# Grouping stage of a graph kernel: one-hots of the source number made on ACT from distances, ranks summed ahead of degrees, scatter places released in parts

## The chip, the cores and the metric

The kernel runs on one core of a Trainium2 chip. The metric is device microseconds from the start to the end of one execution. The core has five engines that run side by side, each through its own instructions in order: TensorE (PE), VectorE (DVE), ScalarE (ACT), GpSimd (POOL) and SyncE (SP, which here issues transfers). They wait for each other through semaphores. The times before are two runs, 14136.74 and 14141.55 us, with a median of 14139.15 us.

## The reference

The input is a graph of 12,500 nodes with 16 features and 400,000 edges sorted by destination. A node number is split into a window (number / 128, 98 windows) and a place within 128 nodes.

```python
def reference(x, src, dst, edge_attr_16, edge_type_90, ...):
    x = _layernorm(x + _L0_gnn_ref(x, src, dst, ...), axis=-1)    # four graph convolutions
    x = _layernorm(x + _L1_gnn_ref(x, edge_attr_16, ..., src, dst, edge_type_90), axis=-1)
    return x

# one convolution of _L0_gnn_ref:
    n = update_fn(nodes)
    n = n * jax.lax.rsqrt(jnp.maximum(sender_deg, 1.0))[:, None]
    n = jax.ops.segment_sum(n[senders], receivers, num_segments=num_nodes)
    n = n * jax.lax.rsqrt(jnp.maximum(receiver_deg, 1.0))[:, None]
# _L1_gnn_ref: a message h[src] @ W_rel[rel_type] * e for each edge, summed by dst
```

## The kernel before, in words

The kernel makes edge records (to about 330 us), groups the edges by the window of their source (to about 3,325 us), computes and writes the place of each group (to about 4,150 us), and then runs four convolution layers and the relational layer. The change touches the grouping and the places.

**Grouping** (functions named `batch`, one per engine). The edges lie as 128 partitions by 3,125 columns. A span is 25 columns (`SUP`), a batch is five spans (`BSUP`, 125 columns). There are 25 batches: a loop of 12 trips with two batches each, and one more. In a batch:

- DVE splits source and destination numbers into high and low parts (lines 901 to 909) and compares all pairs of a span's columns (911).
- For each span DVE makes a one-hot of the source's window (`oh_w`, 926; 98 x 25 = 2,450 elements a partition) and one of its number within 128 nodes (`oh_lo`, 929; 128 x 25 = 3,200). In both, the 25 columns are innermost.
- PE sums from `oh_w` the ranks of a span: five matmuls of 490 columns against `before_b` (1412) and five against `ones_b` (1415). They leave five partial sums next to each other, which DVE reduces from PSUM (`read_ranks`, 917). Right behind the ranks of a span, PE adds its sender degrees into `tally`, 25 matmuls of 98 columns, `oh_lo` against `oh_w` (1420). Operands of one column are elements 50 bytes apart.
- DVE sums the pair comparisons (933, 934), waits until all five ranks are read, and makes group bases and values (938 to 959).
- For each span DVE looks up the base of each edge: a product of `oh_w` and the bases (964), and a reduction over the windows (965), whose input has the windows 100 bytes apart.
- After four conversions (966 to 971) DVE makes for each span `oh_p` (976), `oh_s` (978) and `oh_v` (980, three values at once). PE sums them in 25 matmuls of 96 columns (1429). ACT copies the result out of PSUM (1291, 1293). `oh_p` and `oh_v` have two buffers, so DVE's third span waits for PE's first.

**Places.** When the last batch is done, POOL fills a table (715, 717), which SP writes out (581). DVE computes 500 columns of places in five groups of a hundred (1010, 1012, 1013, each 9,800 elements), adjusts all of them (1014 to 1027) and signals once (`s_place`, 1028). Then POOL issues 500 indirect scatters (723), and SP reads the result back (589) when all have landed. DVE's tables for later loops (1034 to 1084) are made while POOL scatters.

`iota_h` is a row of the numbers 0 to 127 in bfloat16. Line 1149, in the later layers, compares it with values that are stored twice side by side, so that both operands are read in pairs. Line 1332 is ACT's activation with a bias per partition in those layers, 1502 and 1517 are PE's matmuls there.

Of the kernel before, what the change touches and what calls it, by code (L numbers as in the profile page):

```python
# [14 lines left out]
P = 128  # L15
# [15 lines left out]
BIG = 8388608.0  # L31
WSHIFT = 65536.0
# [6 lines left out]
def build(nc, x, src, dst, edge_attr, edge_type, W_in, b_in, W_h0, b_h0, W_h1, b_h1, W_out, b_out,  # L39
# [52 lines left out]
    with ExitStack() as ctx:  # L92
# [105 lines left out]
        iota_b = carve(P * BATCH, BF16).rearrange("p (n k) -> p n k", k=BATCH)  # L198
# [5 lines left out]
        lo_b = carve(PIECE + 1, BF16)  # L204
        vals = carve(3 * PIECE + 1, BF16)[:, 0:3 * PIECE].rearrange("p (a k) -> p a k", a=3)
        phi_b = carve(PIECE + 1, BF16)
        sk_b = carve(PIECE + 1, BF16)
# [6 lines left out]
        oh_w = carve(BSUP * WINDOWS * SUP, BF16).rearrange("p (s w k) -> p s w k", s=BSUP, k=SUP)  # L214
        oh_lo = carve(2 * P * SUP, BF16).rearrange("p (a n k) -> p a n k", a=2, k=SUP)
        oh_p = carve(2 * P * SUP, BF16).rearrange("p (a n k) -> p a n k", a=2, k=SUP)
        oh_s = carve(2 * SLOTS * SUP, BF16).rearrange("p (a n k) -> p a n k", a=2, k=SUP)
        oh_v = carve(2 * 3 * SLOTS * SUP, BF16).rearrange("p (a v n k) -> p a v n k", a=2, v=3, k=SUP)
        looked_flat = carve(WINDOWS * SUP)
        looked = looked_flat.rearrange("p (w k) -> p w k", k=SUP)  # L220
# [26 lines left out]
        lookup = carve(100 * WINDOWS).rearrange("p (g w) -> p g w", w=WINDOWS)  # L247
# [98 lines left out]
        s_bd = sem("blockdiag_loaded")  # L346
        s_dst = sem("dst_loaded")
        s_x = sem("x_loaded")
# [6 lines left out]
        s_wrel_st = sem("relation_weights_stored")  # L355
        s_wrel = sem("relation_weights_ready")
# [21 lines left out]
        s_first = sem("first_dst_loaded")  # L378
        s_key_st = sem("first_dst_stored")
# [8 lines left out]
        s_wt_st = sem("pair_spans_stored")  # L388
        s_wt_ld = sem("pair_spans_loaded")
# [39 lines left out]
        s_ohlo = sem("source_onehots_made")  # L429
        s_rb = sem("window_ranks_in_psum")  # L430
# [5 lines left out]
        s_place = sem("group_places_ready")  # L436
        s_raw = sem("groups_placed")
# [73 lines left out]
        def _(sp):  # L511
# [30 lines left out]
            sp.dma_start(wrel_dram.rearrange("(i r) o -> r i o", i=D), wrel_rows).then_inc(s_wrel_st, 16)  # L542
            sp.wait_ge(s_wrel_st, 16)
# [22 lines left out]
            def span_records(i, h):  # L566
# [9 lines left out]
                         ).then_inc(s_first, 16)  # L576
            sp.wait_ge(s_first, 16)
# [4 lines left out]
            sp.wait_ge(s_place, 1)  # L582
            sp.wait_ge(s_key_st, 16)
# [42 lines left out]
            sp.dma_start(pair_span[0:1, :], pair_span_dram.rearrange("(a b) p -> a (b p)", a=1)).then_inc(s_wt_ld, 16)  # L626
# [29 lines left out]
        def _(pool):  # L656
# [32 lines left out]
            pool.wait_ge(s_wrel, 16)  # L689
# [30 lines left out]
            pool.wait_ge(s_place, 1)  # L720
            for s in range(NSUP):
                for a in range(SETS):
                    pool.indirect_dma_start(group_raw, bass.IndirectOffsetOnAxis(  # L723
                        ap=place_i[:, s * SETS + a:s * SETS + a + 1], axis=0), raw[:, s, a, :], None).then_inc(s_raw, 16)
# [39 lines left out]
        def _(v):  # L764
# [121 lines left out]
            link(v.tensor_copy(iota_b, wide(iota[:, :, None], BATCH)))  # L886
# [10 lines left out]

            def batch(i, h):
# [6 lines left out]
                v.tensor_scalar(vals[:, 0, :], sd_lo[:, 0, :], 1.0, None, ALU.add)  # L905
                v.tensor_scalar(vals[:, 1, :], sd_hi[:, 1, :], 1.0, None, ALU.add)
                v.tensor_copy(vals[:, 2, :], sd_lo[:, 1, :])
                v.tensor_copy(lo_b[:, 0:PIECE], sd_lo[:, 0, :])
# [5 lines left out]
                def read_ranks(j):  # L914
                    m = 5 * h + j
                    v.wait_ge(s_rb, i * TB + (m + 1))
                    last = v.tensor_reduce(ranks[:, j, :, :],
                                           ps[:, 2 * (m % 2):2 * (m % 2) + 2, 0:5 * WINDOWS].rearrange("p a (w k) -> p a w k", k=5),
                                           AX_X, ALU.add)
                    last.then_inc(s_rb_free, 1)  # L920

                for j in range(BSUP):
                    m = 5 * h + j
                    cols = slice(j * SUP, (j + 1) * SUP)
                    v.wait_ge(s_hd, i * TB + (m + 1))
                    v.tensor_tensor(oh_w[:, j, :, :], iota_b[:, 0:WINDOWS, :],
                                    hi_b[:, None, cols].to_broadcast((P, WINDOWS, SUP)), ALU.is_equal).then_inc(s_ohw, 1)
                    v.wait_ge(s_hd, i * TB + (m + 4))
                    v.tensor_tensor(oh_lo[:, m % 2, :, :], iota_b,
                                    lo_b[:, None, cols].to_broadcast((P, P, SUP)), ALU.is_equal).then_inc(s_ohlo, 1)  # L930
                    if j:
                        read_ranks(j - 1)
                link(v.tensor_tensor(same, same, tri[:, None, :, :].to_broadcast((P, BSUP, SUP, SUP)), ALU.mult))
                link(v.tensor_reduce(rank_in.rearrange("p (s k) -> p s k", s=BSUP), same, AX_X, ALU.add))
                read_ranks(BSUP - 1)
# [27 lines left out]
                for j in range(BSUP):  # L963
                    link(v.tensor_tensor(looked, oh_w[:, j, :, :], wide(e_base[:, j, :, None], SUP), ALU.mult))  # L964
                    link(v.tensor_reduce(pos[:, j * SUP:(j + 1) * SUP], looked.rearrange("p w k -> p k w"), AX_X, ALU.add))  # L965
# [635 lines left out]
```

## Time and profile before

| what | us |
|---|---|
| median of the runs shown | 14139.15 |
| the profiled execution, its own time | 14143.23 |
| its span, first to last instruction | 14141.4 |
| PE busy | 6081.8 (43%) |
| DVE busy | 9349.9 (66%) |
| ACT busy | 2416.0 (17%) |
| POOL busy | 5998.1 (42%) |

Shares of busy time are means over stages with different limits. The chain of waits follows the work back from the last instruction: at each step to what released it. The timeline lists instructions in order of time with their duration. A group by line has busy time, the mean duration in ns, and the idle time before its instructions with what ended it. In a row the form `out<-in` names tiles; most tiles are slices of one called `arena`.

### The profile page before, as it was taken

Reading aid. Unit: us, or ns where it says so; the run is one execution under the profiler, and the core shown is the slowest. Engines: PE = TensorE matmul, PEld = TensorE weight load, DVE = VectorE, ACT = ScalarE, POOL = GpSimd, SP = SyncE. Lnnn points to the kernel's source line nnn. Section 1 sums busy time; section 2 is a strip of 40 time slices with the busy share of each in tenths; the row PEclk is TensorE's granted clock in tenths of the full one; section 3 lists DMA queues with packets and bytes.
Section 4 is the critical chain, followed back from the end, with each engine's and each line's share of the span. In section 5 each row is a group of like instructions: output and inputs, shape, how many; then the busy total and the mean of one; then the engine's idle time right before and its main releaser. Section 6 shows DMA issues by size and latency. Waiting matters only on the chain.

```text
span 14141.4 us, 239248 instructions
## 1 busy us (share of the span) xinstructions
PE 6081.8 (43%) x74518; PEld 4739.1 (34%) x74519; DVE 9349.9 (66%) x10636; ACT 2416.0 (17%) x6205; POOL 5998.1 (42%) x6123
## 2 busy tenths in 40 slices
PE   0555555552015655555555656567622222222222
PEld 0333333331004455445544544453222222222221
DVE  4888888888019888988998998897333333333333
ACT  0000000000006611661265126511100000000000
POOL 6000000000767700770176027500377777777776
PEclk9655555555555599559855985697555555555555
DMA  3111111100017787778777877786311011101101
GB/s 110 59 36 36 36 36 36 36 24 13 4 35 258 262 289 244 264 256 304 247 263 263 301 244 262 268 301 222 134 7 7 7 7 7 7 7 7 7 7 8
DMA packets 624438, 1740.66 MB, mean 123 GB/s; under 512 B 189896, under 2 KB 308642, under 8 KB 624130
## 3 DMA queue, kind: packets, MB, share of 16 engines
q1 hardware_dynamic: 344112, 1242.46, 26.9%
q0 software_dynamic: 266464, 496.67, 11.5%
q10 hardware_dynamic: 13810, 0.91, 0.1%
q8 instruction: 25, 0.41, 0.0%
q14 instruction: 27, 0.21, 0.0%
HBM read 1089.71 MB, written 649.56 MB: 123 GB/s over the span
## 4 chain that ended last, share of the span: by engine, by line
DVE 28%; POOL 20%; PE 17%; issue 15%; DMA 14%; DVEq 3%; ACT 2%; SPq 0%; ACTq 0%; POOLq 0%
POOL arena L759 15%; DVE arena L1149 7%; DMA edge_feature_rows<-arena,staged_to 7%; PE ps L1517 5%; DVE arena L965 4%; POOL group_records L723 3%; DMA arena<-group_source_rows 3%; PE ps L1420 3%; DMA arena<-node_relation_table,arena 3%; DVE arena L964 2%; PE ps L1429 2%; DVEq L1161 2%; DVE arena L1138 2%; ACT arena L1324 2%; PE ps L1412 2%
## 5 line engine op out<-in xcount | busy, mean ns | idle before, releaser
L759 POOL DMA_INDIRECT arena<-node_relation_table,arena x3180 | 3015.3, 948 | 1964.2 <-issue 1964.2
L1138 DVE TENSOR_SCALAR arena<-arena,pcol 128x3968 bf16<-128x3968 uint8 x572 | 2485.1, 4345 | 277.9 <-DMA arena<-group_source_rows 138.9
L747 POOL DMA_INDIRECT edge_feature_rows<-arena,staged_to x2288 | 2207.0, 965 | 816.7 <-issue 499.5
L1570 PE MATMUL ps<-arena 128*128 128x32 bf16 x19080 | 927.9, 194 | 3070.8 <-issue 2484.4
L1502 PE MATMUL ps<-arena 128*128 x18304 | 1698.4, 273 | 1212.2 <-ACT arena L1324 821.5
L1149 DVE TENSOR_TENSOR arena<-iota_h,block_dst 128x4096 bf16<-128x4096 bf16 x888 | 2031.7, 2288 | 131.3 <-issue 98.6
L1570 PEld LDWEIGHTS ps<-arena 128*128 128x128 bf16 x19080 | 838.5, 108 | 3160.9 <-issue 3158.0
L1502 PEld LDWEIGHTS ps<-arena 128*128 128x128 bf16 x18304 | 1371.7, 134 | 1539.3 <-issue 1533.5
L1517 PE MATMUL ps<-arena 128*128 128x98 bf16 x28416 | 1443.8, 208 | 1019.5 <-DVE arena L1149 933.0
L1324 ACT CAST arena<-ps 128x784 bf16<-128x784 f32 x2288 | 1843.0, 817 | 0.3
L1243 DVE COPY arena<-arena 128x15 int32 x212 | 39.6, 187 | 2684.9 <-DMA arena<-node_relation_table,arena 2684.9
L1517 PEld LDWEIGHTS ps<-arena 128*128 128x128 bf16 x28416 | 1312.2, 98 | 1151.3 <-DVE arena L1149 707.4
L715 POOL MEMSET arena<- 128x5760 f32 x1 | 4.9, 4897 | 2970.6 <-PE ps L1429 2970.6
L1429 PE MATMUL ps<-arena 128*128 128x96 bf16 x3125 | 543.5, 351 | 1343.8 <-DVE arena L980 1343.8
L1429 PEld LDWEIGHTS ps<-arena 128*128 128x128 bf16 x3125 | 451.9, 146 | 1435.6 <-DVE arena L980 1353.2
L741 POOL MEMSET arena<- 128x9604 f32 x4 | 32.4, 8103 | 1857.1 <-DVE feat L1173 1847.5
L1300 ACT ACTIVATE root<-stat 128x98 f32<-128x98 f32 x4 | 1.1, 285 | 4056.0 <-DVE stat L1189 4048.7
L1332 ACT ACTIVATE block_dst<-arena,block_shift 128x64 bf16 x888 | 309.3, 348 | 2115.5 <-DVE arena L1149 2113.7
L1239 DVE TENSOR_SCALAR arena<-iota_u,arena 128x256 bf16<-128x256 bf16 x3180 | 650.9, 302 | 0.0
L1323 ACT COPY staged_to<-dest_i 128x1 int32 (+1 forms) x2288 | 452.5, 198 | 1035.3 <-DMA edge_feature_rows<-arena,staged_to 851.6
L723 POOL DMA_INDIRECT group_records<-arena x500 | 482.7, 965 | 335.2 <-DVEq L1028 172.4
L1420 PE MATMUL ps<-arena 128*128 128x98 bf16 x3125 | 570.5, 354 | 0.0
(269 smaller groups left out, 6685.4 us busy)
## 6 DMA issues: line engine op xcount, KB each, us to landing
arena<-edge_feature_rows SPq DMA_DIRECT2D x888, 784.0 KB, 4.6
arena<-group_source_rows SPq DMA_DIRECT2D x572, 512.0 KB
edge_feature_rows<-zero_row SPq DMA_DIRECT2D x25, 3920.0 KB, 13.5
node_relation_table<-arena SPq DMA_DIRECT2D x98, 765.0 KB, 3.5
arena<-node_relation_table,arena POOLq DMA_INDIRECT x3180, 2.4
edge_feature_rows<-arena,staged_to POOLq DMA_INDIRECT x2288
arena<-in_edge_attr SPq DMA_DIRECT2D x25, 1000.0 KB, 6.4
group_records<-arena POOLq DMA_INDIRECT x500, 2.1
```

What stands on the lines that cost most here:

```text
L723: pool.indirect_dma_start(group_raw, bass.IndirectOffsetOnAxis(ap=place_i[:, s * SETS + a:s * SETS + a + 1], axis=0), raw[:, s, a, :], Non ...
L747: pool.indirect_dma_start(edge_rows, bass.IndirectOffsetOnAxis(ap=staged_to[:, par, j:j + 1], axis=0), got[:, par, j, :], None).then_inc(s ...
L759: pool.indirect_dma_start(rows2[:, h, u, :], None, tab2, bass.IndirectOffsetOnAxis(ap=staged[:, h, u:u + 1], axis=0)).then_inc(s_rows[h], 16)
L1138: v.tensor_scalar(oh_src[:, par, 0:most, 0:P], rows[:, 0:most, :], pcol1[:, 0:1], None, ALU.is_equal)
L1149: v.tensor_tensor(oh_dst[:, par, :, :].rearrange("p v (n t) -> p v n t", t=2), iota_h[:, :].rearrange("p (n t) -> p n t", t=2)[:, None, :, ...
L1239: last = v.tensor_scalar(onehot[:, h, u, :], iota_u[:, :], dst_rel[:, bass.ds((i * 2 + h) * U + u, 1)], None, ALU.is_equal)
L1324: act.copy(got[:, par, j, :].rearrange("p (b n) -> p b n", b=2), ps[:, 2 * j:2 * j + 2, 0:4 * FW]).then_inc(s_ev, 1)
L1420: last = pe.matmul(tally, oh_lo[:, m % 2, :, k], oh_w[:, j, :, k], start=False, stop=False, skip_group_check=True)
L1429: last = pe.matmul(ps[:, 4 + m % 2, 0:3 * SLOTS], oh_p[:, m % 2, :, k], oh_v[:, m % 2, :, :, k].rearrange("p v n -> p (v n)"), start=k == ...
L1502: last = pe.matmul(ps[:, 2 * j + e // 4, e % 4 * FW:(e % 4 + 1) * FW], oh_src[:, par, j * GE + e, 0:P], xb[:, bass.ds(wins[j], 1), :].rear ...
L1517: last = pe.matmul(ps[:, m % 2, 0:FW], oh_dst[:, m % 2, sk, :], span_rows[m][:, sk, :], start=sk == 0, stop=sk == SLOTS - 1)
L1570: last = pe.matmul(ps_flat[:, bass.ds(spans[k] * (S * H) + w * H, H)], hot, parts[:, h, part, u + k, :], start=False, stop=False, skip_gro ...
```

## The change

ACT makes `oh_lo`: for each of 25 columns the distance |n - source| of all n from 0 to 127 (Abs with the negated number as the bias), and then, over the span, Relu(1 - distance). DVE only negates the numbers (`neg_lo`). All one-hots are laid out with the column outside and the one-hot's index inside, and DVE compares in pairs, with values stored twice (`hi_d`, `phi_d`, `sk_d`, `vals`). PE sums the ranks of all five spans first, in 50 matmuls of 98 columns each, and the degrees of the five after that; ACT, not DVE, copies the finished ranks out of PSUM. The look-up of line 965 reduces contiguous elements. `oh_v` is made by three instructions. Of the places, each hundred is adjusted and released by itself, and POOL waits for one hundred at a time. Some pairs of semaphores are merged, and `iota_b`, a table of numbers, is gone.

```diff
-        iota_b = carve(P * BATCH, BF16).rearrange("p (n k) -> p n k", k=BATCH)
-        oh_w = carve(BSUP * WINDOWS * SUP, BF16).rearrange("p (s w k) -> p s w k", s=BSUP, k=SUP)
-        oh_lo = carve(2 * P * SUP, BF16).rearrange("p (a n k) -> p a n k", a=2, k=SUP)
+        hi_d, phi_d, sk_d = (carve(2 * PIECE, BF16).rearrange("p (k t) -> p k t", t=2) for _ in range(3))
+        neg_lo = carve(PIECE)
+        oh_w = carve(BSUP * WINDOWS * SUP, BF16).rearrange("p (s k w) -> p s k w", s=BSUP, k=SUP)
+        oh_lo = carve(2 * P * SUP, BF16).rearrange("p (a k n) -> p a k n", a=2, k=SUP)
...
             pool.wait_ge(s_prefill, 16)
-            pool.wait_ge(s_place, 1)
             for s in range(NSUP):
+                if s * SETS % GP == 0:
+                    pool.wait_ge(s_place, s * SETS // GP + 1)
...
+            def mark_each(dest, values):
+
+                n = dest.shape[2]
+                return v.tensor_tensor(
+                    paired(dest), iota_h[:, 0:n].rearrange("p (n t) -> p n t", t=2)[:, None, :, :].to_broadcast(
+                        (P, SUP, n // 2, 2)),
+                    values[:, :, None, :].to_broadcast((P, SUP, n // 2, 2)), ALU.is_equal)
...
+                v.wait_ge(s_ohlo, i * TB + 5 * h)
+                v.tensor_scalar(neg_lo, sd_lo[:, 0, :], -1.0, None, ALU.mult).then_inc(s_neg, 1)
...
                 for j in range(BSUP):
                     m = 5 * h + j
                     cols = slice(j * SUP, (j + 1) * SUP)
                     v.wait_ge(s_hd, i * TB + (m + 1))
-                    v.tensor_tensor(oh_w[:, j, :, :], iota_b[:, 0:WINDOWS, :],
-                                    hi_b[:, None, cols].to_broadcast((P, WINDOWS, SUP)), ALU.is_equal).then_inc(s_ohw, 1)
-                    v.wait_ge(s_hd, i * TB + (m + 4))
-                    v.tensor_tensor(oh_lo[:, m % 2, :, :], iota_b,
-                                    lo_b[:, None, cols].to_broadcast((P, P, SUP)), ALU.is_equal).then_inc(s_ohlo, 1)
-                    if j:
-                        read_ranks(j - 1)
+                    mark_each(oh_w[:, j, :, :], hi_d[:, cols, :]).then_inc(s_ohw, 1)
...
-                    link(v.tensor_tensor(looked, oh_w[:, j, :, :], wide(e_base[:, j, :, None], SUP), ALU.mult))
-                    link(v.tensor_reduce(pos[:, j * SUP:(j + 1) * SUP], looked.rearrange("p w k -> p k w"), AX_X, ALU.add))
+                    link(v.tensor_tensor(looked, oh_w[:, j, :, :],
+                                         e_base[:, j, None, :].to_broadcast((P, SUP, WINDOWS)), ALU.mult))
+                    link(v.tensor_reduce(pos[:, j * SUP:(j + 1) * SUP], looked, AX_X, ALU.add))
...
-                    v.tensor_tensor(oh_v[:, m % 2, :, :, :],
-                                    oh_s[:, m % 2, None, :, :].to_broadcast((P, 3, SLOTS, SUP)),
-                                    vals[:, :, None, cols].to_broadcast((P, 3, SLOTS, SUP)), ALU.mult).then_inc(s_ohv, 1)
+                    mark_each(oh_p[:, m % 2, :, :], phi_d[:, cols, :])
+                    link(mark_each(oh_s[:, m % 2, :, :], sk_d[:, cols, :]))
+                    for a in range(3):
+                        last = v.tensor_tensor(paired(oh_v[:, m % 2, :, a, :]), paired(oh_s[:, m % 2, :, :]),
+                                               vals[:, a, cols, None, :].to_broadcast((P, SUP, SLOTS // 2, 2)), ALU.mult)
+                    last.then_inc(s_ohv, 1)
...
+            for k in range(NSUP * SETS // GP):
+                cols = slice(k * GP, (k + 1) * GP)
+                link(v.tensor_tensor(lookup, wide(grp_w[:, cols, None], WINDOWS),
+                                     iota[:, None, 0:WINDOWS].to_broadcast((P, GP, WINDOWS)), ALU.is_gt))
+                link(v.tensor_tensor(lookup, lookup, set_step[:, None, :].to_broadcast((P, GP, WINDOWS)), ALU.mult))
+                link(v.tensor_reduce(place[:, cols], lookup, AX_X, ALU.add))
+                link(v.tensor_tensor(place[:, cols], place[:, cols], grp_r[:, cols], ALU.add))
+                link(v.tensor_tensor(gid[:, cols], gid[:, cols], place[:, cols], ALU.subtract))
+                link(v.tensor_tensor(gid[:, cols], gid[:, cols], grp_inv[:, cols], ALU.mult))
+                link(v.tensor_tensor(place[:, cols], place[:, cols], gid[:, cols], ALU.add))
+                v.tensor_copy(place_i[:, cols], place[:, cols]).then_inc(s_place, 1)
...
             def batch(i, h):
+                for j in range(BSUP):
+                    m = 5 * h + j
+                    act.wait_ge(s_rb, i * (2 * BSUP) + (m + 1))
+                    act.copy(ranks[:, j, :, :], ps[:, 2 * (m % 2):2 * (m % 2) + 2, 0:WINDOWS]).then_inc(s_rb_free, 1)
+                act.wait_ge(s_neg, i * 2 + (h + 1))
+                for j in range(BSUP):
+                    m = 5 * h + j
+                    act.wait_ge(s_hd, i * (2 * BSUP) + (m + 4))
+
+                    for k in range(SUP):
+                        last = act.activation(oh_lo[:, m % 2, k, :], iota_h[:, :], ACT.Abs,
+                                              bias=neg_lo[:, j * SUP + k:j * SUP + k + 1])
+                    last.then_inc(s_dist, 1)
+                    act.wait_ge(s_dist, i * (2 * BSUP) + (m + 1))
+                    act.activation(oh_lo[:, m % 2, :, :], oh_lo[:, m % 2, :, :], ACT.Relu, bias=ones[:, 0:1],
+                                   scale=-1.0).then_inc(s_ohlo, 1)
...
-                    for q in range(5):
-                        pe.matmul(ps[:, r, 0:5 * WINDOWS], before_b[:, :], oh_w[:, j, :, 5 * q:5 * q + 5],
-                                  start=q == 0, stop=q == 4)
+                    for q in range(SUP):
+                        pe.matmul(ps[:, r, 0:WINDOWS], before_b[:, :], oh_w[:, j, q, :], start=q == 0, stop=q == SUP - 1)
...
-                    pe.wait_ge(s_ohlo, c + 1)
+                for j in range(BSUP):
+                    m = 5 * h + j
+                    pe.wait_ge(s_ohlo, i * (2 * BSUP) + (m + 1))
                     for k in range(SUP):
-                        last = pe.matmul(tally, oh_lo[:, m % 2, :, k], oh_w[:, j, :, k], start=False, stop=False,
+                        last = pe.matmul(tally, oh_lo[:, m % 2, k, :], oh_w[:, j, k, :], start=False, stop=False,
                                          skip_group_check=True)
                     last.then_inc(s_hd, 1)
```

## Rows read from the trace of the kernel before

**Rows 1.** The page, chain that ended last: share of the span by line.

```profile
POOL arena L759 15%; DVE arena L1149 7%; DMA edge_feature_rows<-arena,staged_to 7%; PE ps L1517 5%; DVE arena L965 4%; POOL group_records L723 3%; DMA arena<-group_source_rows 3%; PE ps L1420 3%; DMA arena<-node_relation_table,arena 3%; DVE arena L964 2%; PE ps L1429 2%; DVEq L1161 2%; DVE arena L1138 2%; ACT arena L1324 2%; PE ps L1412 2%
```

**Rows 2.** The chain piece by piece to 3,900 us: start, duration, what.

```profile
456.28 13.15 PE ps L1429 x75
...
3302.74 21.76 PE ps L1429 x125
```

**Rows 3.** Timeline of one batch: start, duration, engine, line, operation, tiles.

```profile
599.70 1.82 PE L1412 MATMUL ps<-arena,before_b 128*128 128x490 bf16 x4
...
630.15 3.41 DVE L934 TENSOR_REDUCE arena<-arena 128x125 f32<-128x3125 bf16 x1
...
636.62 0.66 DVE L938 TENSOR_SCALAR feat_t<-feat 128x490 int32<-128x490 f32 x1
...
651.71 2.70 DVE L964 TENSOR_TENSOR arena<-arena 128x2450 f32<-128x2450 bf16 x1
...
688.16 0.29 DVE L966 TENSOR_TENSOR arena<-arena 128x125 f32<-128x125 f32 x1
...
689.53 1.89 DVE L976 TENSOR_TENSOR arena<-arena 128x3200 bf16<-128x3200 bf16 x1
691.34 0.59 DVE L978 TENSOR_TENSOR arena<-arena 128x800 bf16<-128x800 bf16 x1
...
710.46 0.40 DVE L901 CAST arena<-arena 128x250 int32<-128x250 f32 x1
...
715.92 1.49 DVE L926 TENSOR_TENSOR arena<-arena 128x2450 bf16<-128x2450 bf16 x1
```

**Rows 4.** Groups by line and shape, 300 to 3,200 us.

```profile
L965 DVE TENSOR_REDUCE arena<-arena 128x25 f32<-128x2450 f32 x120 | 541.5, 4513 | 4.2
...
L957 DVE TENSOR_REDUCE arena<-feat 128x20 f32<-128x1960 f32 x24 | 52.7, 2195 | 0.8
```

**Rows 5.** The same timeline as rows 3: degree matmuls of one span.

```profile
603.38 4.57 PE L1420 MATMUL ps<-arena 128*128 128x98 bf16 x25
```

**Rows 6.** Timelines of two later stages: weight loads of contiguous operands.

```profile
4601.10 0.62 PEld L1502 LDWEIGHTS ps<-arena 128*128 128x128 bf16 x8 [1.38 <-issue]
...
5002.25 1.47 PEld L1517 LDWEIGHTS ps<-arena 128*128 128x128 bf16 x32 [1.65 <-issue]
```

**Rows 7.** Busy time by stretch, with the granted clock ahead of the DMA share.

```profile
600.00:604.00 4.00, 4.00 (x13) 1.61 (x12) 4.00 (x3) 0.00 (x0) 0.00 (x0) 0.57 1.06 368
604.00:608.00 4.00, 4.00 (x24) 3.20 (x23) 2.74 (x4) 0.00 (x0) 0.00 (x0) 0.86 0.55 191
```

**Rows 8.** The page, costliest groups: DVE's comparison in pairs.

```profile
L1149 DVE TENSOR_TENSOR arena<-iota_h,block_dst 128x4096 bf16<-128x4096 bf16 x888 | 2031.7, 2288 | 131.3 <-issue 98.6
```

**Rows 9.** Groups by line and shape on ACT, 300 to 14,000 us.

```profile
L1324 ACT CAST arena<-ps 128x784 bf16<-128x784 f32 x2288 | 1843.0, 817 | 0.3
...
L1332 ACT ACTIVATE block_dst<-arena,block_shift 128x64 bf16 x888 | 309.3, 348 | 2115.5 <-DVE arena L1149 2113.7 <-issue 1.6
...
L1291 ACT ACT_TABLE_LOAD x12 | 15.4, 1283 | 1572.6 <-PE ps L1429 1572.6
```

**Rows 10.** Timeline near the end of the grouping: two copies on ACT.

```profile
3307.28 0.19 ACT L1291 COPY arena<-ps 128x32 f32<-128x32 f32 x1 [101.08 <-PE ps L1429]
...
3307.37 0.22 ACT L1293 CAST arena<-ps 128x64 bf16<-128x64 f32 x1
```

**Rows 11.** Places: timeline, POOL's groups to 4,250 us, a transfer's time to landing.

```profile
3335.97 10.37 DVE L1010 TENSOR_TENSOR arena<-arena,iota 128x9800 f32<-128x9800 f32 x1
...
3503.19 4.47 POOL L723 DMA_INDIRECT group_records<-arena  x1 [172.40 <-DVEq L1028]
...
L723 POOL DMA_INDIRECT group_records<-arena x500 | 482.7, 965 | 335.2 <-DVEq L1028 172.4 <-issue 162.8
...
group_records<-arena SPq DMA_DIRECT2D x1, 2880.0 KB, 8.6
```

## What the change does to the time: a prediction from the trace

> **What bounds the kernel now.** I read the page's chain of waits first, then the chain of the first 3,900 us piece by piece, then the timeline of one batch. The change touches two stretches only, so what counts is which engine ends each of them last.
>
> The chain by lines [rows 1] names lines 965 and 964 (DVE), 1420, 1429 and 1412 (PE), all of the grouping loop, and POOL's scatter at line 723. In the piecewise chain the slot matmuls of line 1429 come back 25 times, from 456.28 to 3302.74 us [rows 2]: 24 periods, so **118.6 us a batch**. The reader should see that this is a chain, not one full engine: DVE and PE hand work to and fro.
>
> One batch in the timeline [rows 3], between two starts of the same work on DVE: the opening (line 901 to the first window one-hot at 926) takes 715.92 - 710.46 = 5.5 us. Lines 938 to 959 take 651.71 - 636.62 = 15.1. The look-ups of lines 964 and 965 take 688.16 - 651.71 = 36.5, five times 7.3. Four conversions take 1.4 (689.53 - 688.16). Slot one-hots run from 689.53 to 710.46, 20.9. The remaining 39.2 are the rank stage, where DVE waits for PE. There, per span of 25 columns, PE runs 10 matmuls of 490 columns and 25 of 98.
>
> **The change, part by part.**
>
> *Reduction.* Line 965 takes 4.51 us for 2,450 elements read 100 bytes apart. Line 957 reduces 1,960 contiguous elements in 2.195 us [rows 4], so 2,450 contiguous ones cost about 2.7 (2.195 x 2450/1960; bounds 2.7 and the old 4.5; I take 2.7, the same kind of instruction). The product of line 964 stays at 2.7, its operand is float either way. The look-ups fall from 36.5 to 5 x 5.48 = 27.4.
>
> *Rank matmuls.* They become 50 of 98 columns per span, 250 a batch in one run; the same columns, but now contiguous. The nearest rows: line 1420 with strided operands takes 4.57 us for 25 [rows 5], 0.18 each. The same shape with contiguous operands, line 1517, is spaced 1.47/32 = 0.046 us; line 1502 in a stage of low clock 0.62/8 = 0.078 [rows 6]. In the present rank stage, begun at 599.70 [rows 3], the granted clock goes from 0.57 to 0.86 in neighbouring stretches of 4 us [rows 7]: the level of 1.2 GHz, then mostly that of 2.4. A mean of 0.57 over 600 to 604 puts the rise near 603.4, 3.7 us after the start. The new run has no strided part, so I take 46 matmuls at 0.08 (3.7 us), 204 at 0.046 (9.4) and a tail of 0.2: **13.3 us**. Bounds: 11.7 (all fast), 20.2 (all slow), 45 (spacing of line 1420).
>
> *Order.* A batch starts with the opening, 5.5 + 0.3 for short instructions added (one of 125 elements takes 0.29, and they overlap [rows 3]), then the first window one-hot: by line 1149, which has the paired form, 2.288 x 2450/4096 = 1.4 [rows 8]. PE starts at 7.3 and **ends the ranks at 20.6**. DVE meanwhile makes all five one-hots (to 12.8) and lines 933 (3,125 elements, 1.75 at line 1149's rate) and 934 (3.41 [rows 3]), to 18.0: hidden. ACT copies the ranks in DVE's place, 196 elements, some 0.33 each between its rows of 64 and 784 elements [rows 9, 10]; only the last one shows. The degree matmuls, once between the ranks, go behind them and ACT's one-hots; they get 25 x 0.08 = 2.0 per span.
>
> *ACT's one-hots.* This is new work: per span 25 Abs of 128 elements with a bias per partition, then one Relu over 3,200. Nearest row: line 1332, an ACTIVATE with such a bias, 0.348 for 64 elements. The slope is (817 - 220)/720 = 0.83 ns an element, from line 1324 and the copy of 64. So 0.40 for 128; neighbours overlap by 0.10 (the 0.19 copy is followed 0.09 after its start) [rows 9, 10]. That is 0.30 per Abs; bounds 0.17 (as a plain copy) and 0.40 (no overlap). I take 0.30, since line 1332 has the bias. Relu 0.348 + 3136 x 0.83 ns = 2.95. A span: 25 x 0.30 + 2.95 + 0.07 for the wait on its own distances (the overlap lost there and won behind Relu cancel; the 0.07 is an estimate) = **10.5**; five, 52.3. ACT's queue holds the rank copies ahead of these and the slot copies behind; neither is late while the one-hots end before the slots.
>
> *The end of a batch.* Count from the end of the ranks, 20.6. DVE: 0.5 for the copy, 15.1, 27.4, 1.4 = 44.4, then slot one-hots. One span of those: 1.79 (line 1149 scaled to 3,200 [rows 8]), 0.59 for line 978, three products of 800 at 0.59, less overlaps of 0.08 (line 978 starts 1.81 after a 1.89 instruction [rows 3]): 1.71 + 0.62 + 3 x 0.51 = 3.86. Two are ready at 52.1; the third needs a buffer that slot matmuls have read. PE has the last degrees at 0.4 + 52.3 + 2.1 = 54.8 and the first slots at 57.1. So ACT's chain holds DVE by 5 us, and the end is 57.1 + 3 x 3.86 = 68.7. **Period 20.6 + 68.7 = 89.3**, 29.3 less; 25 batches give **732 us**.
>
> The Trainium skill speaks against the move to ACT: "ScalarE: Activation LUTs", section "Rules for kernel authors", would have relu, add and multiply on VectorE, as up to about three times faster per element in bf16. The rows say the same of the instruction: 1.79 us a span on DVE against 10.5. By that rule the five one-hots stay on DVE, 9.0 more there, of which 3 fit beside the ranks, and no hold of 5: 84.3 + 6 = 90.3, within 1 us of the sum. So the sum gains by layout and reduction; the move to ACT is neutral.
>
> *Places in five parts.* POOL's first scatter now starts at 3503.19; it waited 172.4 us for DVE, which takes all five hundreds of places first, from 3335.97 on, with three instructions of 10.4 for each [rows 11]. After the change: some 2.9 for five short instructions moved ahead (500 elements; line 938 takes 0.66 for 490 [rows 3]), 31.2 for the first hundred, 1.3 for four small steps and a cast: POOL starts near 3372, **131 us** sooner. The fill of the table that must precede it lands 8.6 us after its issue [rows 11] and is issued before the look-ups. Later hundreds are ready every 33 us, while POOL spends (482.7 + 162.8)/5 = 129 us on each, so it never waits again. What SP reads back after the fifth part still comes while POOL scatters. The scatter is on the chain [rows 1], so the 131 us count in full. If POOL found a later wait instead, they would be lost.
>
> *Nothing:* the merged semaphores (same transfers, early and long landed) and the removed number table ahead of the loop, one copy.
>
> **Sum.** The profiled run took 14143.2 us (its span 14141.4), 4 above the median of 14139.15. 14143.2 - 732 - 131 = **13,280**. The cut of 863 us is about 6%; a measurement of this kernel tells some 2%, 283 us, from no change.
>
> **Rivals.**
> *ACT cheap* (0.17 per Abs): its span takes 7.3, the one-hots are hidden, and DVE ends 0.5 + 15.1 + 27.4 + 1.4 + 19.3 = 63.7 after the ranks. Period 84.3: 13,155. For it speaks that copies overlap; against it the bias row. Chance 0.15.
>
> *Ranks slow throughout* (0.08 each): ranks end at 27.5, period 96.2: 13,452. For it: the clock of the stage is at its low level when a run begins [rows 7]; against it, it rose even with the strided matmuls. Chance 0.17.
> The Trainium skill, "TensorE: Matmul & The Clock Gate", section "Back-to-back issue gap", gives about 81 ns for a sustained stream of weight load and matmul of 128 columns, which would be this rival at any clock. The row of line 1517, 46 ns, is against it.
>
> *ACT dear*: 0.40 per Abs without overlap, or two table loads a span of 1.283 each [rows 9] because Abs and Relu don't share one. Either gives 13.0 a span, 65 a batch, period 102.3: 13,605. Against it: one load per trip of the loop now, and Sqrt apart no function of ACT brings another. Chance 0.10.
>
> *The scatter doesn't start sooner in effect* (another wait takes the place): 13,411. Chance 0.04.
>
> *Slower*: contiguous operands don't help and each short matmul keeps the 0.18 us of line 1420. Then 250 of them end at 52.5; after ACT's 52.7 the last degrees and the first three slots take 4.5 each and set the pace, and the batch ends 75 later: 127.5, 8.9 above today. 222 lost, 131 won: 14,234. It is slower from a spacing of about 0.17 on, where the period passes 118.6 + 131/25 = 123.8. For it: twice as many weight loads as now; against it line 1517. Chance 0.04; more than 2% slower needs it together with a dear ACT.
>
> **How the numbers follow.** The forecast has the remaining 0.50, with a range of its own of 13,200 to 13,380 (ACT at 0.28 to 0.33, the clock rising sooner or later). With the cheap ACT, the slow ranks and the scatter rival it holds 0.86, so the range is 13,130 to 13,480. Faster by over 2% means below 13,856: all but the last rival, 0.94 after a discount for what I don't see; within 2%, 0.05; slower, 0.01.
>
> **What would show it.** A period near 89 us between slot runs; line 965 near 2.7 us; 250 rank matmuls in 13 us with the granted clock rising inside the run; Abs starts 0.30 apart and no table load between Abs and Relu; DVE idle 5 us before the third slot one-hot of a batch, released by PE; POOL's first scatter some 47 us after the last slot matmul instead of 179. The forecast is wrong if the ranks last 20 us, if ACT's span is far from 10.5, or if POOL's first scatter waits past the first hundred places.

## The result and the profile after

The changed kernel takes 13,350.65 us (two runs, 13,339.31 and 13,361.98) against 14,139.15: a ratio of **0.944, 95% interval 0.940 to 0.948**. The forecast was 13,280 with a range of 13,130 to 13,480. The time lies in the range, 71 us above the forecast. One term of the sum is behind most of that.

The profiled execution took 13,361.98 us, its span is 13,360.1, which is 781 below the span before. Where those 781 us come from is read best from busy time by stage. Each row has the stretch (us), its length, then busy time and instructions of PE, PE's weight loads, DVE, ACT and POOL, then the granted clock, the DMA share and GB/s. The kernel before:

```profile
350.00:3325.00 2975.00, 1565.36 (x7501) 1056.96 (x7501) 2579.26 (x2035) 55.48 (x263) 4.37 (x7) 0.60 0.11 36
3325.00:4149.00 824.00, 5.56 (x23) 4.67 (x23) 194.70 (x88) 1.41 (x2) 488.43 (x502) 0.50 0.04 8
4149.00:10104.00 5955.00, 3571.22 (x47885) 2834.57 (x47885) 5123.45 (x3481) 2358.36 (x5939) 2264.23 (x2318) 0.73 0.76 262
10104.00:14141.40 4037.40, 936.41 (x19099) 840.61 (x19099) 1290.44 (x4908) 0.73 (x2) 3015.30 (x3180) 0.50 0.10 8
```

The kernel after, with the stages cut at the same events (last slot matmul, last scatter, first gather of the relational layer):

```profile
350.00:2573.00 2223.00, 853.58 (x12501) 808.94 (x12501) 1993.02 (x2056) 1379.57 (x3637) 2.40 (x6) 0.60 0.15 49
2573.00:3342.00 769.00, 6.04 (x24) 5.01 (x23) 197.72 (x109) 1.75 (x4) 564.84 (x502) 0.50 0.04 9
3342.00:9304.00 5962.00, 3536.94 (x47885) 2815.33 (x47885) 5121.63 (x3481) 2359.40 (x5939) 2271.42 (x2319) 0.74 0.76 261
9304.00:13360.10 4056.10, 934.66 (x19100) 841.04 (x19099) 1298.58 (x4908) 0.79 (x2) 3033.40 (x3180) 0.50 0.09 7
```

Grouping gives 752 us, the places only 55, and the untouched layers take 26 back. POOL's busy time in the places stage grows from 488 to 565 us, although it issues the same 500 scatters. That is the line to follow up.

First the grouping. One batch in the timeline after, answering to [rows 3] (start, duration, engine, line; a bracket is the idle time ahead and what ended it):

```profile
529.31 0.38 DVE L911 CAST arena<-arena 128x250 int32<-128x250 f32 x1
...
535.71 6.81 DVE L903 TENSOR_TENSOR arena<-iota_h,arena 128x2450 bf16<-128x2450 bf16 x5
...
537.20 2.22 PE L1422 MATMUL ps<-arena,before_b 128*128 128x98 bf16 x25 [5.57 <-DVE arena L903]
...
549.32 1.29 PE L1424 MATMUL ps<-arena,ones_b 128*128 128x98 bf16 x25
550.65 0.32 ACT L1285 COPY feat<-ps 128x196 f32<-128x196 f32 x1 [1.93 <-PE ps L1424]
550.87 7.41 ACT L1292 ACTIVATE arena<-iota_h,arena 128x128 bf16<-128x128 bf16 x25
551.00 0.67 DVE L935 TENSOR_SCALAR feat_t<-feat 128x490 int32<-128x490 f32 x1 [3.33 <-ACT feat L1285]
...
561.17 7.39 ACT L1292 ACTIVATE arena<-iota_h,arena 128x128 bf16<-128x128 bf16 x25
...
565.95 2.70 DVE L961 TENSOR_TENSOR arena<-arena 128x2450 f32<-128x2450 bf16 x1
568.60 2.96 ACT L1296 ACTIVATE arena<-arena,ones 128x3200 bf16<-128x3200 bf16 x1
568.68 2.71 DVE L963 TENSOR_REDUCE arena<-arena 128x25 f32<-128x2450 f32 x1
...
602.50 2.22 PE L1431 MATMUL ps<-arena 128*128 128x98 bf16 x25 [8.07 <-ACT arena L1296]
...
606.70 2.31 DVE L903 TENSOR_TENSOR arena<-iota_h,arena 128x3200 bf16<-128x3200 bf16 x2 [3.89 <-PE ps L1440]
...
618.11 0.37 DVE L911 CAST arena<-arena 128x250 int32<-128x250 f32 x1
```

The period is 618.11 - 529.31 = **88.8 us**, where 118.6 stood [rows 2]. On DVE, the stage from the first window one-hot to the first instruction behind the ranks falls from some 39 us to 15.3 (535.71 to 551.00), and the look-ups from 36.5 to 27.4. The opening rises by 0.9 and the slots, with the hold described next, by 2.1. PE has all ranks done at about 550.6, 13.4 us after it began. ACT's Abs are 0.30 apart and a span of one-hots is 561.17 - 550.87 = 10.3. Behind the chain of ACT, DVE sits idle 3.9 us before its third slot one-hot, released by PE.

The granted clock rises inside the run of ranks; busy time by stretch, after (columns as above):

```profile
537.00:541.00 4.00, 3.80 (x47) 3.80 (x48) 4.00 (x4) 1.28 (x1) 0.00 (x0) 0.50 1.06 364
541.00:551.00 10.00, 9.61 (x206) 9.46 (x204) 6.63 (x4) 1.64 (x6) 0.00 (x0) 0.97 0.27 91
```

47 matmuls fall in 3.8 us at 1.2 GHz, 206 in the next 9.6 us, nearly all at 2.4 GHz. Before, the clock rose and fell within the rank stage, from 0.57 to 0.86 [rows 7] and on:

```profile
608.00:612.00 4.00, 4.00 (x14) 1.62 (x13) 2.26 (x2) 0.00 (x0) 0.00 (x0) 0.71 0.00 0
612.00:616.00 4.00, 4.00 (x24) 3.23 (x23) 2.20 (x2) 0.00 (x0) 0.00 (x0) 1.00 0.00 0
```

PE shows as busy all the time there too, so why the clock fell is not shown.

Now the places. The timeline after, from the first scatter on, answering to [rows 11]:

```profile
2619.61 10.36 DVE L1014 TENSOR_TENSOR arena<-arena,iota 128x9800 f32<-128x9800 f32 x1
2620.59 10.32 POOL L723 DMA_INDIRECT group_records<-arena  x1 [41.43 <-DVE arena L1022]
2630.01 10.37 DVE L1016 TENSOR_TENSOR arena<-arena,set_step 128x9800 f32<-128x9800 f32 x1
2631.22 10.01 POOL L723 DMA_INDIRECT group_records<-arena  x1 [0.31 <-issue]
2640.41 10.36 DVE L1017 TENSOR_REDUCE arena<-arena 128x100 f32<-128x9800 f32 x1
2641.54 0.96 POOL L723 DMA_INDIRECT group_records<-arena  x1 [0.30 <-issue]
2642.81 0.96 POOL L723 DMA_INDIRECT group_records<-arena  x1 [0.30 <-issue]
```

A scatter that starts beside line 1014 or 1016 ends only 0.9 us after that DVE instruction has ended, as if it began its own 0.96 us then: it takes 10.0 to 10.4 us. Beside the reduction of line 1017 scatters run at their usual pace. Four of the five hundreds are looked up while POOL scatters, each with two such instructions, so eight scatters are held some 9.3 us each: 74 of the 76 us by which POOL's time for the 500 scatters grows (482.7 to 558.8).

### The profile page after: what moved, and what is told of

It reads as the page before. It is cut to its first block, busy times and chain, and to the rows that moved or that the text cites. A ratio compares the mean times of both kernels' runs of the same rounds, so it can differ in the third digit from the quotient of the medians.

```text
span 13360.1 us, 252703 instructions
## 1 busy us (share of the span) xinstructions
PE 5334.5 (40%) x79518; PEld 4472.6 (33%) x79519; DVE 8773.6 (66%) x10680; ACT 3741.5 (28%) x9580; POOL 6098.2 (46%) x6123
## 4 chain that ended last, share of the span: by engine, by line
POOL 22%; DVE 20%; issue 17%; DMA 15%; PE 12%; ACT 10%; DVEq 3%; SPq 0%; ACTq 0%; POOLq 0%
POOL arena L759 16%; DVE arena L1143 7%; ACT arena L1292 7%; DMA edge_feature_rows<-arena,staged_to 6%; PE ps L1528 5%; POOL group_records L723 4%; DMA arena<-group_source_rows 4%; DMA arena<-node_relation_table,arena 3%; DVEq L1155 2%; DVE arena L1132 2%; ACT arena L1334 2%; PE ps L1422 1%; DVE arena L903 1%; PE ps L1424 1%; ACT arena L1296 1%
## 5 line engine op out<-in xcount | busy, mean ns | idle before, releaser
L759 POOL DMA_INDIRECT arena<-node_relation_table,arena x3180 | 3033.4, 954 | 1964.8 <-issue 1964.8
L1513 PE MATMUL ps<-arena 128*128 x18304 | 1665.3, 271 | 1251.7 <-ACT arena L1334 773.9
L1581 PEld LDWEIGHTS ps<-arena 128*128 128x128 bf16 x19080 | 838.9, 108 | 3179.2 <-issue 3178.4
L1513 PEld LDWEIGHTS ps<-arena 128*128 128x128 bf16 x18304 | 1354.4, 133 | 1563.0 <-issue 1557.4
L1528 PE MATMUL ps<-arena 128*128 128x98 bf16 x28416 | 1440.8, 207 | 1024.4 <-DVE arena L1143 938.6
L1528 PEld LDWEIGHTS ps<-arena 128*128 128x128 bf16 x28416 | 1309.1, 98 | 1156.4 <-DVE arena L1143 711.9
L1292 ACT ACTIVATE arena<-iota_h,arena 128x128 bf16<-128x128 bf16 x3125 | 924.4, 387 | 0.0
L1431 PE MATMUL ps<-arena 128*128 128x98 bf16 x3125 | 277.9, 283 | 1074.8 <-ACT arena L1296 1074.8
L723 POOL DMA_INDIRECT group_records<-arena x500 | 558.8, 1118 | 204.1 <-issue 162.7
L1431 PEld LDWEIGHTS ps<-arena 128*128 128x128 bf16 x3125 | 251.2, 142 | 1099.9 <-ACT arena L1296 1099.9
```

Source lines behind the costliest of these rows:

```text
L759: pool.indirect_dma_start(rows2[:, h, u, :], None, tab2, bass.IndirectOffsetOnAxis(ap=staged[:, h, u:u + 1], axis=0)).then_inc(s_rows[h], 16)
L1292: last = act.activation(oh_lo[:, m % 2, k, :], iota_h[:, :], ACT.Abs, bias=neg_lo[:, j * SUP + k:j * SUP + k + 1])
L1431: last = pe.matmul(tally, oh_lo[:, m % 2, k, :], oh_w[:, j, k, :], start=False, stop=False, skip_group_check=True)
L1513: last = pe.matmul(ps[:, 2 * j + e // 4, e % 4 * FW:(e % 4 + 1) * FW], oh_src[:, par, j * GE + e, 0:P], xb[:, bass.ds(wins[j], 1), :].rear ...
L1528: last = pe.matmul(ps[:, m % 2, 0:FW], oh_dst[:, m % 2, sk, :], span_rows[m][:, sk, :], start=sk == 0, stop=sk == SLOTS - 1)
L1581: last = pe.matmul(ps_flat[:, bass.ds(spans[k] * (S * H) + w * H, H)], hot, parts[:, h, part, u + k, :], start=False, stop=False, skip_gro ...
```

## The experiments

The changed kernel was run again as the common measure of the first set.

> The changed kernel once more, so that the others have it on the same chip. About 13,350 us, grouping period 88.8 us, the 500 scatters in some 721 us with eight of them at 10 us and more.

It took 13,366.4 us (median of four) on a chip where the kernel before took 14,160.6: ratio 0.944, 0.943 to 0.946. The differences below are against this run or, for the second set, between ratios to the kernel before.

**1. All places before the first scatter.**

```diff
-                    pool.wait_ge(s_place, s * SETS // GP + 1)
+                    pool.wait_ge(s_place, NSUP * SETS // GP)
```

> The changed kernel, but POOL waits for all five hundreds of places before its first scatter. Theory (DVE's look-ups with two operands hold POOL's scatters up for as long as they last): the first scatter comes 131 us later, none lasts 10 us, the 500 take about 645 us as before, and the kernel is 131 - 76 = 55 us slower, about 13,405. Rival (the scatters became slower for a reason of their own, such as the order or the memory traffic): they still take 721 us, and the kernel is 131 us slower, about 13,480.

13,421.3 us, 55 more than the changed kernel; ratio 0.948, 0.946 to 0.949. POOL's scatters, group by line (busy, mean ns, idle ahead):

```profile
L723 POOL DMA_INDIRECT group_records<-arena x500 | 484.3, 969 | 334.1 <-DVE arena L1022 171.5 <-issue 162.6
```

A mean of 969 ns, as before (965), once no look-up runs beside them; 1,118 in the changed kernel. So the slow scatters come from the overlap itself, not from their order or the memory traffic, and the release in parts is worth 55 us net.

**2. One operand of the look-ups in PSUM.**

```diff
+            link(v.tensor_copy(ps[:, 6, 0:WINDOWS], iota[:, 0:WINDOWS]))
+            link(v.tensor_copy(ps[:, 6, P:P + WINDOWS], set_step[:, :]))
...
-                                     iota[:, None, 0:WINDOWS].to_broadcast((P, GP, WINDOWS)), ALU.is_gt))
-                link(v.tensor_tensor(lookup, lookup, set_step[:, None, :].to_broadcast((P, GP, WINDOWS)), ALU.mult))
+                                     ps[:, 6:7, 0:WINDOWS].to_broadcast((P, GP, WINDOWS)), ALU.is_gt))
+                link(v.tensor_tensor(lookup, lookup, ps[:, 6:7, P:P + WINDOWS].to_broadcast((P, GP, WINDOWS)), ALU.mult))
```

> The changed kernel, but lines 1014 and 1016 read their second operand (the numbers of the windows, the steps) from PSUM instead of SBUF. Theory (what holds POOL is a DVE instruction with two SBUF operands): no scatter over 5 us while the look-ups run, 500 scatters in about 645 us, and the kernel 76 us faster than the changed one, about 13,275. Rival (any long DVE instruction in float holds POOL): eight scatters stay at 10 us, 13,350.

13,280.2 us, 86 less than the changed kernel; ratio 0.938, 0.936 to 0.940. The timeline of its first scatters:

```profile
2622.82 10.36 DVE L1016 TENSOR_TENSOR arena<-arena,ps 128x9800 f32<-128x9800 f32 x1
2623.80 1.07 POOL L723 DMA_INDIRECT group_records<-arena  x1 [42.02 <-DVE arena L1024]
2625.17 0.99 POOL L723 DMA_INDIRECT group_records<-arena  x1 [0.31 <-issue]
...
2633.21 10.36 DVE L1018 TENSOR_TENSOR arena<-arena,ps 128x9800 f32<-128x9800 f32 x1
2634.05 0.95 POOL L723 DMA_INDIRECT group_records<-arena  x1 [0.30 <-issue]
```

The DVE instructions last exactly as long as before, in the same places, and no scatter waits for them. It is not just any long instruction that holds POOL but one with both operands in SBUF. The rival falls. POOL's time for the 500 scatters is 75 us less than in the changed kernel's profile on this chip (482.6 against 557.3). The other 11 are no gain of this edit as far as the record shows: the gathers of the relational layer, whose time varies by itself (last point of the next section), were 14 us shorter in its profile (3,014.5 against 3,028.7).

**3. The reduction alone.** In the kernel before, only the product is stored in the other order:

```diff
-        looked = looked_flat.rearrange("p (w k) -> p w k", k=SUP)
+        looked = looked_flat.rearrange("p (k w) -> p w k", k=SUP)
```

> The kernel before with one part of the change alone: the product of line 964 is stored with the windows innermost, so that line 965 reduces contiguous elements; all else is as it was. Theory (the reduction was slow by its stride alone): line 965 falls from 4.51 to 2.7 us, the period from 118.6 to 109.6, the kernel by 226 us to about 13,913. Rival (the stride only moves from the read to the write): line 964 rises by as much, no change.

It is not faster: ratio 1.002, 1.001 to 1.003 (14,167.0 against 14,139.3 us). Its groups by line, answering to [rows 4]:

```profile
L964 DVE TENSOR_TENSOR arena<-arena 128x2450 f32<-128x2450 bf16 x120 | 568.6, 4739 | 3.3
L965 DVE TENSOR_REDUCE arena<-arena 128x25 f32<-128x2450 f32 x120 | 324.7, 2706 | 4.1
```

The reduction falls to 2.71 us as priced, but the product, which now writes 392 bytes apart, rises from 2.71 to 4.74. The rival was right: the stride moved from the read to the write. The 9.1 us a batch in the changed kernel therefore come from `oh_w` itself having the windows innermost, so that neither side is strided.

**4. DVE makes the one-hots again.** The new layout stays, ACT copies ranks only, and PE has ranks and degrees of a span side by side:

```diff
-                v.tensor_scalar(neg_lo, sd_lo[:, 0, :], -1.0, None, ALU.mult).then_inc(s_neg, 1)
+                v.tensor_copy(lo_d, wide(sd_lo[:, 0, :, None], 2))
...
                     mark_each(oh_w[:, j, :, :], hi_d[:, cols, :]).then_inc(s_ohw, 1)
+                    v.wait_ge(s_hd, i * TB + (m + 4))
+                    mark_each(oh_lo[:, m % 2, :, :], lo_d[:, cols, :]).then_inc(s_ohlo, 1)
...
-                for j in range(BSUP):
-                    m = 5 * h + j
-                    pe.wait_ge(s_ohlo, i * (2 * BSUP) + (m + 1))
+                    pe.wait_ge(s_ohlo, c + 1)
```

> The changed kernel, but DVE makes the one-hots of the source's number again, by comparing pairs in the new layout, and PE has ranks and degrees of a span next to each other again; ACT still copies the ranks. Theory (the gain in grouping is layout and the contiguous reduction, the move to ACT is neutral): ranks end near 25 us into the batch, DVE needs 63.7 more, period near 89, 13,350 within 40. Rival (the move to ACT matters because DVE has 9 us less): period 94 to 98, 13,480 to 13,580.

13,396.5 us, 30 more than the changed kernel; ratio 0.946, 0.945 to 0.948. Its timeline:

```profile
534.17 0.38 DVE L910 CAST arena<-arena 128x250 int32<-128x250 f32 x1
...
540.78 15.49 DVE L902 TENSOR_TENSOR arena<-iota_h,arena 128x2450 bf16<-128x2450 bf16 x10
...
624.59 0.38 DVE L910 CAST arena<-arena 128x250 int32<-128x250 f32 x1
```

A period of 90.4 us: ten comparisons take 15.5 us in the rank stage, and no hold follows before the slots. So 28.2 of the 29.8 us a batch are had without ACT's one-hots and without the new order; the two together are worth 1.6. Where most of them are had shows in one line of PE, in a stretch with a granted clock of 1.00 (2.4 GHz):

```profile
552.52 1.29 PE L1417 MATMUL ps<-arena 128*128 128x98 bf16 x25
```

The degree matmuls of a span take 1.29 us there. Before, they took 4.57 [rows 5], and in the next span 4.56 at a granted clock of 1.00 as well:

```profile
611.43 4.56 PE L1420 MATMUL ps<-arena 128*128 128x98 bf16 x25
```

Five spans save 16.4 us in a stage in which DVE waited for PE, and the look-ups save 9.1. Which operand made the degree matmuls slow is the question of run 5.

**5. Which strided operand was slow.** `oh_lo` keeps the old layout, so that of the degree matmuls only the weight load is strided:

```diff
-        oh_lo = carve(2 * P * SUP, BF16).rearrange("p (a k n) -> p a k n", a=2, k=SUP)
+        oh_lo = carve(2 * P * SUP, BF16).rearrange("p (a n k) -> p a n k", a=2, k=SUP)
...
-                        last = act.activation(oh_lo[:, m % 2, k, :], iota_h[:, :], ACT.Abs,
+                        last = act.activation(oh_lo[:, m % 2, :, k], iota_h[:, :], ACT.Abs,
...
-                        last = pe.matmul(tally, oh_lo[:, m % 2, k, :], oh_w[:, j, k, :], start=False, stop=False,
+                        last = pe.matmul(tally, oh_lo[:, m % 2, :, k], oh_w[:, j, k, :], start=False, stop=False,
```

> The changed kernel, but the one-hots of the source's number keep the old layout (columns innermost), so that of each degree matmul only the weight load reads elements 50 bytes apart; its moving operand stays contiguous. Theory (the strided weight load set the 0.18 us of line 1420): 25 degree matmuls take 4.5 us instead of 2.2, the last ones end 2.3 later, period near 91, some 60 us slower than the changed kernel. Rival (the strided moving operand set it): 25 take about 2.2, no change of the period, unless ACT's strided writes cost time of their own, which its 7.4 us for 25 Abs would show.

14,304.2 us in a single run, beside 14,166.2 for the kernel before; far over both expectations. The timeline of ACT and of PE, one line each, then a group by line:

```profile
645.27 14.86 ACT L1292 ACTIVATE arena<-iota_h,arena 128x128 bf16<-128x128 bf16 x25
```

```profile
716.24 2.27 PE L1431 MATMUL ps<-arena 128*128 128x98 bf16 x25 [15.38 <-ACT arena L1296]
```

```profile
L1292 ACT ACTIVATE arena<-iota_h,arena 128x128 bf16<-128x128 bf16 x2000 | 1184.7, 1079 | 0.0
```

On the question asked, the rival holds: 25 degree matmuls take 2.27 us with strided weights, not 4.5. The granted clock was 0.50 there (1.2 GHz), and the changed kernel takes 2.22 at that level; strided weights at 1.00 were not run. Yet the 0.18 us was no matter of the clock: before, with both operands strided, a degree matmul took 0.18 at 1.00 (the row of 611.43) and a slot matmul 0.17 at 0.50 (the last row of [rows 2], 125 in 21.76 us). The 4.57 us of [rows 5] belong to the strided moving operand, or to both strided together; that pair was not separated further. The time lost here is ACT's: an Abs that writes its 128 results 50 bytes apart takes 1,079 ns instead of 387, and 25 take 14.9 us. ACT's chain then sets the whole batch, 126.3 us.

**6. DVE makes one span of five.** A version against the hold of 3.9 us: DVE makes the first span's one-hots in its idle time ahead of the ranks, ACT the other four.

```diff
+                v.wait_ge(s_hd, i * TB + (5 * h + 4))
+                mark_each(oh_lo[:, (5 * h) % 2, :, :], lo_d[:, :, :]).then_inc(s_lo0, 1)
                 link(v.tensor_tensor(same, same, tri[:, None, :, :].to_broadcast((P, BSUP, SUP, SUP)), ALU.mult))
...
                 act.wait_ge(s_neg, i * 2 + (h + 1))
-                for j in range(BSUP):
+                for j in range(1, BSUP):
...
```

> The changed kernel, but DVE makes the one-hots of the first of five spans, ahead of its wait for the ranks; ACT makes four. Theory (ACT's chain holds DVE 3.9 us a batch at the third slot one-hot, and DVE has 3.3 us idle before the ranks): the hold is gone, the period is near 85, the kernel some 95 us faster than the changed one, about 13,255. Rival (the hold passes to another wait, such as PE's slots): no more than 30 us faster.

13,255.9 us, ratio 0.938, 0.936 to 0.939; against 0.944 that is some 90 us less. Its timeline on DVE:

```profile
606.34 0.37 DVE L913 CAST arena<-arena 128x250 int32<-128x250 f32 x1
...
628.33 0.66 DVE L940 TENSOR_SCALAR feat_t<-feat 128x490 int32<-128x490 f32 x1 [1.80 <-ACT feat L1290]
...
691.58 0.38 DVE L913 CAST arena<-arena 128x250 int32<-128x250 f32 x1
```

The period is 85.2 us; of DVE's idle time only the wait for the ranks is left, 1.8 us instead of 3.3 (beside gaps under 0.4). So the hold was real and did not pass to another wait; 25 times the 3.6 us of the period are the 90.

**7. All together:** the split of run 6, the PSUM operands of run 2, and places released by twenties (`GP = 20`).

> The split of one-hots, the look-ups' second operands in PSUM, and places released by twenties instead of hundreds. The three don't meet, so 95 + 76 + 25 us should add up: about 13,155. If one of them only moves a wait, the sum falls short by its part.

13,149.9 us, ratio **0.930, 0.929 to 0.932**, the fastest version here, some 200 us under the changed kernel. POOL's scatters:

```profile
L725 POOL DMA_INDIRECT group_records<-arena x500 | 482.8, 966 | 180.0 <-issue 162.5 <-DVE arena L1029 17.5
```

POOL waits 17.5 us for its first places instead of 41.4, and the scatters keep their pace. The three parts add up.

## Why the prediction was right or wrong, point by point

- **Reduction:** 2.7 us priced, 2.71 measured. The look-ups take 593.37 - 565.95 = 27.4 in the batch shown, as in the sum. What the step didn't say is that the product stays at 2.7 only because `oh_w` has the windows innermost too; run 3 shows that reordering the product alone gives nothing.
- **Rank matmuls:** 13.3 us priced, 13.4 measured, with the rise of the clock inside the run. The rise came 4.4 us after the start, where the step had 3.7; it counted from 599.70, but the first rank matmul of that batch began at 599.30. The *ranks slow throughout* rival falls: 206 matmuls of 98 columns in 9.6 us are 47 ns each. The Trainium skill's 81 ns for a weight load and matmul of 128 columns ("TensorE: Matmul & The Clock Gate", "Back-to-back issue gap") would be 62 for 98 columns, an estimate in proportion to the columns; these rows do not show it, and the measurement decides.
- **Opening:** 5.8 us priced, 6.4 measured. The values stored twice have 250 elements, and the step allowed too little for them.
- **ACT's one-hots:** 0.30 us per Abs and 10.5 a span priced, 0.30 and 10.3 measured, no table load between Abs and Relu. The *ACT dear* and *ACT cheap* rivals both fall. Five spans take 51.6 us (the sum has 52.3, though five times its 10.5 are 52.5). The hold was put at 5 us and is 3.9.
- **The move to ACT is neutral:** the sum had 90.3 us a batch with DVE's one-hots, run 4 measured 90.4, and by the way it was worked out: 8.7 us more of comparisons (15.49 against 6.81), of which 3.3 fill the idle time ahead of the ranks, and no hold of 3.9. On the price of the instruction, a span costs 1.7 us on DVE in run 4 and 10.3 on ACT. The Trainium skill's advice to keep such work on VectorE ("ScalarE: Activation LUTs", "Rules for kernel authors") points the same way. For the batch, where each engine waits for another, the choice is worth 1.6 us, and a split is better than either (run 6).
- **Period:** 89.3 priced, 88.8 measured. Some of this closeness is luck: the opening came out 0.6 longer and the hold 1.1 shorter, and the two errors partly cancel. Grouping gave 752 us, 20 more than the 732 of the sum. The mean period (the starts of lines 901 and 911 in 25 batches) is 29.85 us shorter, 746 in 25. In the last batch the slot matmuls end 2.5 us sooner behind DVE, and the first batch began 2.7 us sooner, which differs by as much between runs of the same code (351.3 and 353.8).
- **Places in five parts: this step failed.** It had POOL start near 48 us after the last slot, which it did (2620.59 against a last slot matmul at 2572.6). It then said that POOL "never waits again" and that "the 131 us count in full". It checked the semaphores and not what else scatter and look-up share. Runs 1 and 2 show the missing term: eight scatters held by DVE instructions with two operands in SBUF, 74 of the 76 us by which the 500 scatters got longer. The net gain is 131 - 76 = 55 us. The rival of a scatter that doesn't start sooner in effect had the right place but priced a full loss and gave no mechanism.

A row of before could have told it. In the timeline, DVE's next instruction with two SBUF operands stands beside the first scatter of [rows 11]:

```profile
3502.39 4.33 DVE L1029 SCALAR_TENSOR_TENSOR arena<-arena 128x4000 f32<-128x4000 bf16 x1 [0.15 <-DVE arena L1027]
```

That first scatter took 4.47 us instead of 0.96, and it too ended 0.9 us after the DVE instruction (3507.66 against 3506.72): the same pattern, once. The Trainium skill states the rule in "SBUF — State Buffer", section "Who interferes with whom": a DVE instruction with two SBUF inputs contends with a GpSimd instruction that reads SBUF, one with at most one SBUF input outside the two-port modes does not, and a reduction does not on trn2. All three cases are in the rows above: lines 1014 and 1016 (10.3 us), the PSUM operands (0.96), line 1017 (0.96). The same section tells of a probe in which a `tensor_tensor` did not stall a DMA; here each one of 10.4 us with both inputs in SBUF held POOL's next issue of a transfer for some 9.3 us, and the measurement decides.

- **The rest:** the layers, costed at nothing, took 26 us more. 18 of them are POOL's gathers of the relational layer, 3,015.3 us busy before and 3,033.4 after, with code that is the same. Among the runs here of kernels that share this stage it varies on its own: 3,014.5 in run 2, 3,036.2 in run 1. Why is left open, as are the other 8 us.

In sum: 732 became 752, 131 became 55, and 0 became -26, which makes 781 instead of 863 in the profiled execution.

## What to carry to other kernels

Before a transfer that POOL issues is started earlier, look at what DVE will run beside it: each DVE instruction of 4.3 us and more with both operands in SBUF held the next scatter here until it ended, and one operand in PSUM took the hold away. A scatter already under way was not held (that of 2651.66 took 0.96, though line 1014 began at 2652.12), and beside instructions of 0.26 us no delay shows (lines 1018 to 1021). When a layout makes a strided read slow, change it at the source, since a strided write in between cost as much (run 3). Work moved to a second engine pays only up to the point where that engine's chain ends last; here four spans of five on ACT beat five and none.

## What the runs showed of the hardware that was not expected

- ACT writing bfloat16 results 50 bytes apart: 1,079 ns for 128 elements, against 387 contiguous.
- DVE writing float results 392 bytes apart: 4.74 us for 2,450 elements, against 2.71; about the same as reading them 100 bytes apart (4.51 against 2.71).
- Strided weight loads cost PE next to nothing while the moving operand was contiguous: 2.27 us for 25 matmuls, against 2.22 with contiguous ones, both at a granted clock of 0.50.
- With both operands strided, matmuls of 96 and 98 columns took 0.17 us each at a granted clock of 0.50 and 0.18 at 1.00: the higher level gave nothing back.
